# A graph-attention layer on one core: value rows padded to 544 bytes, and a rearranged ramp

## The chip, the cores and the metric

The kernel runs on one core of one Trainium2 chip. The metric is the device time of one execution in microseconds (us); the median of three executions of the kernel before is 277.23 us (277.0 to 277.7).

The engines are named as in the profile: PE is TensorE (matmuls), PEld its weight loads, DVE is VectorE, ACT is ScalarE, POOL is GpSimd, SP is SyncE (it only issues transfers here).

## The reference, cut to what matters

N = 4096 nodes, 128 features. `adj` is a 4096 x 4096 int32 matrix of zeros and ones.

```
h   = max(layernorm(x), 0)
Wh  = h @ W;  s1 = Wh @ a1;  s2 = Wh @ a2
e   = leaky_relu(s1[:, None] + s2[None, :], 0.2)
att = softmax(where(adj > 0, e, -9e15), axis=1)
out = x + elu(att @ Wh)
```

## The kernel before

**The trick.** exp(leaky_relu(s1_i + s2_j)) is a product of a factor of i and a factor of j, one pair of factors where s1_i + s2_j is positive and another where it is negative. So the kernel never forms the exponentials of a 4096 x 4096 matrix. It prepares for every node j two value rows of 129 numbers (`prod`: Wh_j times the factor of either sign, and the factor itself as column 129, which sums to the denominator), and sums them over the neighbours of i with 0/1-like masks: mask A (`V`) holds the edges of one sign, mask B (`BT`) those of the other.

**The value rows.** Each row is kept in f16 as a high part and a remainder, side by side: 2 x 129 = 258 numbers, 516 bytes. `Y[:, s, a, :]` is the row of slot s for mask a (a = 0 for A, 1 for B); on a partition the rows of s = 0, a = 0; s = 0, a = 1; s = 1, a = 0 and so on lie directly behind one another. There are 32 slots of 128 nodes.

**The stream.** The output is made in 8 groups (`w`) of 4 tiles (`b`) of 128 nodes. A tile is two halves (`hf`) of 16 slots, so a group has 8 halves (index `r`), and a half has 16 pairs of matmuls: `sum_a` (line 1127, weights V, moving operand the A row of the slot) and `sum_b` (line 1131, weights BT, moving operand the B row). That is 8 x 8 x 32 = 2048 matmuls of 258 columns. The A sums go to the banks PA0 and TP, the B sums to PB0 and PR, by the parity of b. In the first group the halves run in the order (tile 0, half 0), (1, 0), (0, 1), (1, 1), and then tile by tile, and the first eight slots of the third and fourth half are summed ahead ("quarters").

**What the stream needs.** For each half DVE makes `V` from the loaded int32 tile (`code_edges`, line 452), then `BT = V & signs` (`mask_b`, line 460) and `V = V ^ BT` (`mask_a`, line 464). V and BT are rings of four halves: `code_edges` of a half waits until PE has summed the half four before (`half_summed`). The signs (`T_mem`, one 128 x 512 operation for each slot and group, line 920) come from ACT, a group ahead; for the first group DVE makes four in each half of the slots (`first_signs`, line 500). When a tile is done ACT scales the B sums (`scale_sums`, line 987), DVE adds the A sums (`add_sums`, line 638), and only then may the tile after next use the banks (`sums_read`). SP loads each int32 tile (2 MB) as soon as `code_edges` has read the one before it in that buffer.

**The ramp.** Before the stream, for each group g of 4 slots: statistics of x (DVE, POOL), transposition and projection (PE, lines 1090, 1091, 1111), copy of the transposed tile (`store_hT`, ACT, line 915), exponential factors (`factors`, ACT, line 930), value rows (`scale_rows`, DVE, line 487), high part (`high`, ACT, line 935), remainder (POOL, line 400; the last group DVE, line 611). ACT puts the signs of the first group into the spaces between these by a table (`BEHIND_...`). Two rows of s1 are spread over the partitions by PE and copied to `s1row`: the first by ACT (line 963), the second by DVE (line 597). The other six go through DRAM and come back by a POOL transfer; ACT waits for it before it starts the signs of group 2.

**Beside the stream in the first group.** The mean of all value rows (for nodes without a neighbour) is summed by PE for six of the groups (`sum_rows`, line 1100) and by DVE for the last two (lines 779, 796, 799). The extremes of s2 (lines 606, 607) are turned by PE, spread, and tested (`choose_path`): the flag decides by a branch on every engine whether the fast path may run. On DVE the branch comes after `code_edges(1, 1)` and before the masks of the second half of group 1.

Every engine works its list in the order written; there is no planner.

## Time and profile before

| what | us |
|---|---|
| median of three executions | 277.23 |
| the profiled execution, its own time | 278.07 |
| its span (first to last instruction) | 276.4 |
| PE busy | 265.9 (96%) |
| PE weight loads busy | 231.5 (84%) |
| DVE busy | 246.1 (89%) |
| ACT busy | 192.5 (70%) |
| POOL busy | 43.5 (16%) |
| granted PE clock over the execution, share of full speed | 0.993 |

The span is the part in which engines work; 1.67 us of the execution's own time lie around it. A matmul's busy time overlaps with that of the next one (each record lasts about 0.27 us, and they start 0.11 us apart), so PE's speed is read from starts, not from durations. A row of the timeline gives the start, the duration, engine, line, operation and operands; `x8` merges eight records, and a bracket tells how long the engine sat idle before and what ended it.

### The profile page before, as it was taken

How to read it: one execution, taken by the hardware profiler on the slowest of the kernel's cores; microseconds unless marked ns; L12 is line 12 of the kernel's file. 1: busy time of each engine (PE TensorE's matmuls, PEld its weight loads, DVE VectorE, ACT ScalarE, POOL GpSimd, SP SyncE). 2: the span in 40 equal slices, each digit the busy share in tenths (PEclk: the TensorE clock that was granted, in tenths of full speed). 3: DMA queues.
4: the chain of work that ended last, by engine and by line, in shares of the span. 5: the costliest groups of instructions: out<-in, count | busy, mean ns of one | idle time of the engine just before them, and what ended most of it. 6: DMA issues, size and time to landing. Idle time of an engine off the chain costs nothing.

```text
span 276.4 us, 6634 instructions
## 1 busy us (share of the span) xinstructions
PE 265.9 (96%) x2303; PEld 231.5 (84%) x2303; DVE 246.1 (89%) x501; ACT 192.5 (70%) x335; POOL 43.5 (16%) x68
## 2 busy tenths in 40 slices
PE   7999999899899999999999999999999999999991
PEld 5888988788788888888888888888888888888880
DVE  4799999999799999987999789978997899789983
ACT  2589997997999877787778777877787778001020
POOL 4389992110000100010001000100010000100000
PEclk9999999999999999999999999999999999999997
DMA  7999808089988897888788868898888878100100
GB/s 216 418 437 429 339 0 306 0 302 420 413 311 321 331 376 285 322 337 289 285 311 337 299 273 303 308 337 303 289 318 330 301 249 330 81 2 0 40 19 26
DMA packets 7527, 73.19 MB, mean 265 GB/s; under 512 B 903, under 2 KB 1557, under 8 KB 3029
## 3 DMA queue, kind: packets, MB, share of 16 engines
q1 hardware_dynamic: 6624, 69.47, 66.7%
q0 software_dynamic: 736, 3.42, 3.2%
q8 instruction: 10, 0.16, 0.2%
q10 hardware_dynamic: 148, 0.07, 0.1%
q14 instruction: 9, 0.07, 0.1%
HBM read 70.85 MB, written 2.11 MB: 264 GB/s over the span
## 4 chain that ended last, share of the span: by engine, by line
PE 81%; DVE 10%; issue 4%; DMA 2%; ACT 1%; DVEq 1%; ACTq 0%
PE PR L1131 18%; PE TP L1127 18%; PE PB L1131 18%; PE PA L1127 17%; DVE V L452 3%; DVE BT L460 2%; DMA BT<-in_W 2%; PE PB L1100 2%; PE TP L1091 2%; PE TP L1090 2%; PE PJ L1111 1%; PE PT L1111 1%; DVE V L464 1%; PE PA L1122 1%; PE PJ L1062 1%
## 5 line engine op out<-in xcount | busy, mean ns | idle before, releaser
L920 ACT ACTIVATE T_mem<-s1row,s (+1 forms) x248 | 156.2, 710 | 2.7 <-issue 2.3
L1127 PE MATMUL PA<-Y,V 128*128 128x258 f16 x512 | 115.4, 272 | 1.8 <-issue 1.0
L1131 PE MATMUL PB<-Y,BT 128*128 128x258 f16 x512 | 115.5, 273 | 0.0
L1127 PE MATMUL TP<-Y,V 128*128 128x258 f16 x512 | 113.7, 272 | 0.0
L1131 PE MATMUL PR<-Y,BT 128*128 128x258 f16 x512 | 113.6, 273 | 0.0
L452 DVE TENSOR_SCALAR V<-adj_sb 128x2048 uint8<-128x2048 int32 x64 | 78.8, 1231 | 12.9 <-PE PR L1131 8.8
L1127 PEld LDWEIGHTS PA<-Y,V 128*128 128x128 fp8e4 x512 | 50.1, 98 | 9.6 <-issue 2.3
L1127 PEld LDWEIGHTS TP<-Y,V 128*128 128x128 fp8e4 x512 | 50.1, 98 | 7.4 <-issue 0.2
L1131 PEld LDWEIGHTS PB<-Y,BT 128*128 128x128 fp8e4 x512 | 49.5, 97 | 7.5
L1131 PEld LDWEIGHTS PR<-Y,BT 128*128 128x128 fp8e4 x512 | 49.5, 97 | 7.5
L460 DVE TENSOR_TENSOR BT<-V,T_mem 128x512 int32<-128x512 int32 x62 | 42.8, 691 | 1.7 <-ACT T_mem L920 1.5
L464 DVE TENSOR_TENSOR V<-V,BT 128x512 int32<-128x512 int32 x62 | 43.2, 696 | 0.3
L418 POOL DMA_DIRECT2D out<-scratch x7 | 7.6, 1091 | 193.2 <-DVE scratch L672 193.2
L987 ACT ACTIVATE WhM<-PR,E 128x258 f32<-128x258 f32 x16 | 7.6, 472 | 24.1 <-PE PR L1131 24.0
L987 ACT ACTIVATE WhM<-PB,E 128x258 f32<-128x258 f32 x16 | 7.6, 473 | 22.4 <-PE PB L1131 22.4
L400 POOL TENSOR_TENSOR Y<-WhM,Y 128x258 f16<-128x258 f32 x28 | 21.6, 803 | 0.0
L996 ACT ACTIVATE scratch<-scratch 128x128 f32<-128x128 f32 x4 | 1.2, 310 | 15.2 <-DVE scratch L694 12.2
L374 POOL TENSOR_TENSOR rstd<-rstd,minushalf 128x4 f32<-128x4 f32 x8 | 10.1, 1268 | 0.6
L431 DVE BATCH_NORM_STATS2 stats<-x_sb 128x6 f32<-128x128 f32 x32 | 6.9, 277 | 3.6 <-DMA x_sb<-in_x 3.6
L935 ACT ACTIVATE Y<-WhM 128x1032 f16<-128x1032 f32 x8 | 8.5, 1068 | 1.7 <-DVE WhM L487 1.6
L1091 PE MATMUL TP<-negident,mv 128*128 128x128 f32 x48 | 9.3, 275 | 0.0
L1090 PE MATMUL TP<-ident,x_sb 128*128 128x128 f32 x48 | 9.3, 275 | 0.0
(131 smaller groups left out, 187.5 us busy)
## 6 DMA issues: line engine op xcount, KB each, us to landing
adj_sb<-in_adjT SPq DMA_DIRECT2D x30, 2048.0 KB, 7.8
adj_sb<-in_adjT SPq DMA_DIRECT2D x4, 1024.0 KB, 10.2
x_sb<-in_x SPq DMA_DIRECT2D x8, 256.0 KB, 4.8
out<-scratch POOLq DMA_DIRECT2D x7, 256.0 KB, 3.1
s1row<-s_rows POOLq DMA_DIRECT2D x1, 1536.0 KB, 10.7
out<-scratch SPq DMA_DIRECT2D x4, 64.0 KB, 2.2
BT<-in_W ACTq DMA_DIRECT2D x1, 64.0 KB, 4.5
BT<-in_a ACTq DMA_DIRECT2D x2, 0.5 KB
```

The source lines that it names most:

```text
L374: pool.tensor_tensor(rstd[:, slots(w)], rstd[:, slots(w)], minushalf[:, slots(w)], ALU.pow).then_inc(rstd_ready, 1)
L400: pool.tensor_tensor(Y[:, g * B + b, :, C:2 * C], prod[:, g % RING, b], Y[:, g * B + b, :, 0:C], ALU.subtract).then_inc(y_ready, 1)
L452: dve.tensor_scalar(V[:, r % R, :], adj_sb[:, b, hf * HC:(hf + 1) * HC], 0.0, float(EDGE), ALU.is_gt, ALU.mult).then_inc(v_ready, 1)
L460: dve.tensor_tensor(half_words(BT, r), half_words(V, r), signs, ALU.bitwise_and).then_inc(bt_ready, 1)
L464: dve.tensor_tensor(half_words(V, r), half_words(V, r), half_words(BT, r), ALU.bitwise_xor).then_inc(at_ready, 1)
L920: act.activation(T8[:, (w + 1) % 2, s, :], s1row[:, bass.ds(w * GC, GC)], ACT.Sign, bias=s12[:, s, 1:2]).then_inc(signs_ready, count)
L935: act.activation(y_half(g, 0), prod[:, g % RING], ACT.Copy).then_inc(high_ready, 1)
L987: act.activation(partB[:, b, :], PB[b % 2][:, 0:2 * C], ACT.Copy, scale=E[:, 1, bass.ds(w * B + b, 1)]).then_inc(partB_ready, 1)
L1090: nc.tensor.matmul(TP[:, b * P:(b + 1) * P], x_sb[:, s, :], ident[:, :], start=True, stop=False)
L1091: t = nc.tensor.matmul(TP[:, b * P:(b + 1) * P], mv[:, s, 0:1].to_broadcast([P, P]), negident[:, :], start=False, stop=True)
L1127: return nc.tensor.matmul(PA[b % 2][:, 0:2 * C], fp8_slot(V, r, s % HS), Y[:, s, 0, :], start=s == 0, stop=s == S - 1)
L1131: return nc.tensor.matmul(PB[b % 2][:, 0:2 * C], fp8_slot(BT, r, s % HS), Y[:, s, 1, :], start=s == 0 and not beside, stop=s == S - 1)
```

## The change

**Padding.** A value row takes 272 places of f16 (544 bytes) in place of 258; the matmuls still read 258.

**Startup.** W is loaded ahead of a1 and a2. PE's filler matmuls (`keep_busy`) are 5 and 0 in place of 4 and 3 around the spreading of a1 and a2. The first transposition waits for its four tiles one at a time. The spreading of a1's product, and the factors of group 0, change places with their neighbours on ACT.

**Ramp.** DVE makes 4 and 2 of the first signs (before 4 and 4), the first four in two pairs with `read_s12(5)` between them; ACT makes two more. The second row of s1 is copied by ACT behind `high(4)`. `code_edges(0, 3)` moves from group 6 to group 7 of the loop. The masks of the two quarters, and of the two remainders, are one operation for both halves. The extremes of s2 are taken behind these masks, and turned by PE after the third half in place of the second.

**The last two groups' part of the mean.** DVE's multiplications and additions go; in their place the inverse factors (8 columns) are scaled and split into two f16 parts (three small operations), PE sums the eight finished value rows with them as weights of 2 columns (`sum_late_rows`, after the sixth half), DVE copies the 2 x 258 result, and PE adds its parts with two matmuls.

**Order at the branch.** DVE makes the masks of the second half of group 1 (and the edges of the third) ahead of the branch; the loop starts one half later. ACT makes 8 (before 10) signs of group 1 ahead of the first `scale_sums`.

```diff
+    YC = 2 * C + 14
...
-        Y = sb("Y", [P, S, 2, 2 * C], f16)
+        Y = sb("Y", [P, S, 2, YC], f16)
...
-    DVE_SIGNS = 4
+    DVE_SIGNS = (4, 2)
...
                 if g == 4:
                     negate_s2(3)
-                    first_signs(3, 1)
+                    first_signs(3, 1, 0, 0, DVE_SIGNS[0] // 2)
...
+                if g == 4:
+                    first_signs(3, 1, 0, DVE_SIGNS[0] // 2, DVE_SIGNS[0])
...
-                if g == 5:
-                    dve.wait_ge(row_done, 2)
-                    dve.tensor_copy(s1row[:, GC:2 * GC], p_row).then_inc(row_stored[1], 1)
-                if g == 6:
+                if g == 7:
                     code_edges(0, 3)
-                if g == 7:
-                    quarter_masks(2)
-                    quarter_masks(3)
+                    quarter_masks()
             negate_s2(7)
...
-            first_signs(7, 2)
+            first_signs(7, 2, 0, B - DVE_SIGNS[1])
...
-            masks_behind_quarter(2)
-            masks_behind_quarter(3)
+            masks_behind_quarters()
+
+            dve.wait_ge(s12_ready, G)
+            dve.tensor_reduce(mm[:, 0:1], s12[:, :, 1], AX.X, ALU.max).then_inc(mm_step, 1)
+            dve.tensor_reduce(mm[:, 1:2], s12[:, :, 1], AX.X, ALU.min, negate=True).then_inc(mm_step, 1)
...
-            dve.wait_ge(y_ready, S)
-            for k in range(2):
...
-                dve.tensor_tensor(last_rows(k), last_rows(k), per_slot(invf[:, G - 2 + k, :], D), ALU.mult).then_inc(rows_step, 1)
...
+            dve.tensor_scalar(late, late, 2.0 ** 14, MAX_F16, ALU.mult, ALU.min).then_inc(pieces_step, 1)
+            dve.tensor_copy(inv16[:, :, 0], late).then_inc(pieces_step, 1)
+            dve.tensor_tensor(inv16[:, :, 1], late, inv16[:, :, 0], ALU.subtract).then_inc(pieces_step, 1)
             add_sums(0, 1)
-            dve.wait_ge(rows_step, 2)
-            dve.tensor_tensor(last_rows(0), last_rows(0), last_rows(1), ALU.add).then_inc(rows_step, 1)
-            for k, n in enumerate((2, 1)):
-                dve.wait_ge(rows_step, 3 + k)
-                dve.tensor_tensor(last_rows(0)[:, 0:n, :], last_rows(0)[:, 0:n, :], last_rows(0)[:, n:2 * n, :],
-                                  ALU.add).then_inc(rows_step, 1)
             code_edges(0, 6)
             masks(0, 6)
             choose_path()
+            dve.wait_ge(late_summed, 1)
+            dve.tensor_copy(rowsum[:, :], p_late).then_inc(rowsum_ready, 1)
...
             code_edges(1, 1)
...
             dve.wait_ge(mean_ready, 2)
+            step(1, 1, False)
 
             dve.wait_ge(flag_ready, 1)
             usual = dve.value_load(flag[0:1, 0:1], min_val=0, max_val=1)
...
+            act.dma_start(W_sb[:, :], W[:, :]).then_inc(w_loaded, 16)
             for a, v in enumerate((a1, a2)):
                 act.dma_start(a_row[0:1, a * D:(a + 1) * D], v.unsqueeze(0)).then_inc(a_loaded, 16)
-            act.dma_start(W_sb[:, :], W[:, :]).then_inc(w_loaded, 16)
...
-            BEHIND_FACTORS = {2: (0, 2), 3: (3, 5), 4: (7, 9), 5: (11, 12), 6: (19, 21), 7: (23, 24)}
-            BEHIND_COPY = {3: (5, 6), 4: (9, 10), 5: (16, 18), 6: (21, 22), 7: (24, 25)}
-            BEHIND_HIGH = {2: (2, 3), 3: (6, 7), 4: (10, 11), 5: (18, 19), 6: (22, 23), 7: (25, 28)}
+            BEHIND_FACTORS = {2: (0, 2), 3: (3, 4), 4: (7, 9), 5: (11, 12), 6: (19, 20), 7: (23, 24)}
+            BEHIND_COPY = {3: (4, 6), 4: (9, 10), 5: (16, 18), 6: (20, 22), 7: (24, 27)}
+            BEHIND_HIGH = {2: (2, 3), 3: (6, 7), 4: (10, 11), 5: (18, 19), 6: (22, 23), 7: (27, 30)}
...
+                if g == ROWS + 2:
+                    act.wait_ge(row_done, 2)
+                    act.activation(s1row[:, GC:2 * GC], p_row, ACT.Copy).then_inc(row_stored[1], 1)
...
-            signs(1, 0, 10)
+            signs(1, 0, 8)
...
-            keep_busy(PJ[:, 0, :], 4)
+            keep_busy(PJ[:, 0, :], 5)
             pe.wait_ge(a_loaded, 32)
             nc.tensor.matmul(PR[:, 0:2 * D], ones[0:1, :], a_row, start=True, stop=True).then_inc(a_spread, 1)
-            keep_busy(PJ[:, 0, :], 3)
...
+            def sum_late_rows():
+
+                pe.wait_ge(pieces_step, 3)
+                pe.wait_ge(y_ready, S)
+                for k in range(LATE * B):
+                    t = nc.tensor.matmul(p_late, inv16[:, k, :], Y[:, S - LATE * B + k, 0, 0:2 * C], start=k == 0,
+                                         stop=k == LATE * B - 1)
...
+                    if first and r == R + 1:
+                        sum_late_rows()
```

## Rows read from the trace of the kernel before

**Rows 1.** The page's first part: busy time, share of the span, instructions.

```profile
PE 265.9 (96%) x2303; PEld 231.5 (84%) x2303; DVE 246.1 (89%) x501; ACT 192.5 (70%) x335; POOL 43.5 (16%) x68
```

**Rows 2.** Busy time in one stretch: each engine's us, then PE clock, DMA share, GB/s.

```profile
102.00:130.60 28.60, 28.60 (x259) 24.89 (x257) 25.59 (x43) 22.10 (x38) 1.18 (x1) 1.00 0.86 315
```

**Rows 3.** Timeline of PE, 148 to 151 us: start, duration, line, operands.

```profile
148.68 0.27 PE L1127 MATMUL TP<-Y,V 128*128 128x258 f16 x1
...
150.35 0.27 PE L1131 MATMUL PR<-Y,BT 128*128 128x258 f16 x1
150.47 0.27 PE L1127 MATMUL TP<-Y,V 128*128 128x258 f16 x1
150.57 0.27 PE L1131 MATMUL PR<-Y,BT 128*128 128x258 f16 x1
```

**Rows 4.** Timeline of PE: the stream's first matmul and its two long gaps.

```profile
38.31 0.27 PE L1127 MATMUL PA<-Y,V 128*128 128x258 f16 x1
...
52.72 0.27 PE L1131 MATMUL PR<-Y,BT 128*128 128x258 f16 x1
54.03 0.27 PE L1127 MATMUL PA<-Y,V 128*128 128x258 f16 x1 [1.03 <-issue]
...
72.50 0.27 PE L1131 MATMUL PB<-Y,BT 128*128 128x258 f16 x1
73.57 0.27 PE L1127 MATMUL PA<-Y,V 128*128 128x258 f16 x1 [0.80 <-DVE V L464]
```

**Rows 5.** Timeline of DVE: the operations that the change touches, and two ends.

```profile
34.88 0.68 DVE L597 COPY s1row<-PA 128x512 f32<-128x512 f32 x1
...
42.87 0.84 DVE L519 TENSOR_TENSOR BT<-V,T_mem 128x256 int32<-128x256 int32 x1
...
45.14 1.66 DVE L500 TENSOR_SCALAR T_mem<-s1row,stats 128x512 int8<-128x512 f32 x4
...
52.04 1.29 DVE L779 TENSOR_TENSOR WhM<-WhM,invf 128x512 f32<-128x512 f32 x2
...
53.45 0.48 DVE L638 SCALAR_TENSOR_TENSOR WhM<-PA,E,WhM 128x258 f32<-128x258 f32 x1
...
57.45 0.68 DVE L796 TENSOR_TENSOR WhM<-WhM 128x512 f32<-128x512 f32 x1
58.17 0.76 DVE L799 TENSOR_TENSOR WhM<-WhM 128x256 f32<-128x256 f32 x2
...
61.62 0.21 DVE L621 TENSOR_SCALAR ok<-mmB,shift 128x1 f32<-128x1 f32 x1
...
70.99 0.69 DVE L460 TENSOR_TENSOR BT<-V,T_mem 128x512 int32<-128x512 int32 x1 [1.53 <-ACT T_mem L920]
...
270.50 0.74 DVE L712 SCALAR_TENSOR_TENSOR WhM<-TP,E,WhM 128x129 f32<-128x129 f32 x2 [0.64 <-PE TP L1127]
```

**Rows 6.** Timeline of ACT: last transposition's copy, last high part, signs, a scaled sum.

```profile
36.69 0.58 ACT L915 ACTIVATE T_mem<-TP 128x512 f32<-128x512 f32 x1
...
42.90 1.08 ACT L935 ACTIVATE Y<-WhM 128x1032 f16<-128x1032 f32 x1 [1.61 <-DVE WhM L487]
...
46.42 6.22 ACT L920 ACTIVATE T_mem<-s1row,s 128x512 int8<-128x512 f32 x10
...
69.18 5.01 ACT L920 ACTIVATE T_mem<-s1row,s  x8 [1.98 <-issue]
74.10 0.46 ACT L987 ACTIVATE WhM<-PR,E 128x258 f32<-128x258 f32 x1
```

**Rows 7.** The chain that ended last, near its start: start, us, what.

```profile
0.87 0.53 ACTq L902
...
1.69 4.52 DMA BT<-in_W
```

**Rows 8.** Timeline of PE: one kind of transposition, early and three us later.

```profile
8.03 1.06 PE L1081 MATMUL TP<-ident,scratch 128*128 128x128 f32 x4
...
11.31 0.66 PE L1081 MATMUL TP<-ident,scratch 128*128 128x128 f32 x4
```

142 lines of the change are left out of this document (76 added, 66 removed).

## The prediction, made before the changed kernel ran

> **What bounds the kernel now.** I read the page's busy shares first [rows 1]: PE is busy 96% of the span, but DVE 89%, so either could set the end. The busy time by stretches settles it for the middle [rows 2]: in 28.6 us PE is never idle while DVE works 25.59 us and ACT 22.10 us. So in the steady part PE alone sets the pace, with 3.0 us of room on DVE and 6.5 us on ACT in each group.
>
> Then PE's starts. In a half that begins at 148.68 us, the seventeenth matmul starts at 150.47 us [rows 3]: 1.79 us for 16, or 111.9 ns each. Over the whole stretch from 73.57 us (the matmul with number 288 of the stream, counted from 0: nine halves of 32 are done) to its end near 270.2 us, which I place from the DVE operation at 270.50 us that waits for it [rows 4, 5], it is 1760 matmuls in some 196.7 us, 111.8 ns each. 258 columns at 2.4 GHz (granted clock 1.00 [rows 2]) would be 107.5 ns.
>
> The third reading is the timeline of PE between 38 and 74 us [rows 4]. The stream starts at 38.31 us and should reach matmul 288 at 38.31 + 288 x 0.1118 = 70.5 us; it does at 73.57 us. Of the 3.06 us lost, 1.20 us lie in the gap at 52.72 (1.31 less 0.11), 0.96 us in the gap at 72.50, and most of the rest in small matmuls between halves. In both long gaps PE waits for DVE: for `add_sums(0, 0)`, which ends at 53.93 us [rows 5], and for the masks of half (1, 1), which DVE starts at 70.99 us, behind the branch, after 1.53 us without work [rows 5]. The profile puts that idle time down to ACT's signs, but ACT had been idle since 69.18 - 1.98 = 67.2 us [rows 6], so the signs were done; the branch is what is left. So the ramp's end is set by DVE, with ACT close behind it (its ten signs end at 46.42 + 6.22 = 52.6 us [rows 6], and `scale_sums` for the addition at 53.45 us follows them), and everything after 73.57 us by PE.
>
> **The padding.** What would aligned rows give? The steps between starts in [rows 3] are 0.12, then 0.10. The view rounds to 0.01 us, so a shown 0.10 is truly below 110 ns, and a shown 0.12 above it. I counted the 196 steps from 129.79 to 151.69 us in that view by the matmul they belong to. Value row k starts at 516 k bytes, which is 0, 4, 8 or 12 bytes past a multiple of 16 in turn; the row of an even slot for mask A is the one at 0 (150.47 us is slot 8 of its half, counted from 148.68 us as slot 0). Its 49 steps read 0.11 (39 times), 0.10 (8) and 0.12 (2): mean 108.8 ns. The 147 steps of the other three read 0.11 (107 times) and 0.12 (40), never 0.10: mean 112.7 ns. So one matmul in four is cheap, and it is the one whose moving row starts at a multiple of 16 bytes. With 544 bytes to a row all do. Rounding leaves about 1 ns; I take 109.2 ns for all, the value that makes one short and three of 112.6 give 111.8. The saving is 2.6 ns a matmul: 1760 x 2.6 = 4.5 us behind matmul 288. Bounds: 107.5 ns (the columns alone, -7.6 us) and, if the short step belonged to something else with a period of four (mask and slot parity also select the weights' address), 111.8 ns (0), or 112.7 ns for all (+1.6 us). I hold to 109.2 since it is read from the same matmul with the same operands.
>
> The Trainium skill weighs in twice, and both speak for less. "TensorE: Matmul & The Clock Gate", section on the wait of 56 against 53.3 ns, gives a warm start-to-start of N / 2.4 plus about 2.5 ns; that is 110.0 ns for 258 columns, and by it the padding saves 1.8 ns x 1760 = 3.1 us. The trace has steps below 110, so I hold it a little pessimistic. "SBUF — State Buffer", the note on cachelines, says that each access that crosses to a new 16-byte line pays. 516 bytes touch 33 such lines from any of the four starts, so counting lines the padding would save nothing; the unequal steps speak against that.
>
> Can the others follow? A group of 256 matmuls shrinks from 28.6 to 28.0 us; DVE's 25.59 us and ACT's 22.10 us [rows 2] still fit. Transfers move 315 GB/s at 0.86 of their time now; 2% more is asked. At the very end DVE waited 0.64 us for PE's last sum [rows 5]; that half's work behind it and the 6 us from there to the end of the span stay. Seven halves earlier gained 0.6 us, so this cover is used up but not exceeded.
>
> **Startup.** W's transfer is issued at 1.69 us behind those of a1 and a2, the first of them at 0.87 us [rows 7]. It goes first now: 0.8 us earlier at best. The transpositions behind it also need DVE's normalised rows, and these depend on POOL's power; I take 0.5 us, between 0 and 0.8.
>
> **Ramp, ACT.** It is the fullest engine until 46 us, so what it gains and loses is traced first. It gains the 0.5 us of startup and loses a copy like the one in [rows 6] for the second row (0.6 us): `factors(6)` stays where it is. One sign instead of two ahead of the last `store_hT` brings that from 36.69 us [rows 6] to 36.1 us (a sign is 5.01 / 8 = 0.63 us or 6.22 / 10), so the last projection and the stream start 0.55 us earlier: 37.75 us. Then come the two signs that DVE had, +1.25 us; but `high(7)` waits 1.61 us for DVE's last value rows [rows 6], and this is where they go: the signs of group 1 start at 46.42 - 1.61 + 1.25 = 46.1 us.
>
> **Ramp, DVE.** Removed: the row copy (0.68), two of the four signs at 45.14 (0.83), 1.29 for line 779, 0.68 + 0.76 for lines 796 and 799 [rows 5]. Joined masks: 4 operations of 256 columns between 42.87 and 44.9 us become 2 of 512 (0.69 each, as line 460 in [rows 5]): -0.6, and as much work again behind the remainder: -0.2. Added: three tiny operations like line 621 (0.2 each) and the copy of 2 x 258 from PSUM, at most what line 638 takes for 258 columns (0.48): +1.1. Sum: -3.9 us. `code_edges(0, 3)` only moves: ahead of it the last value rows are ready about 1.4 us earlier, behind it the quarter masks are ready at 44.1 us as now. PE wants them at 37.75 + 64 x 0.1092 = 44.7 us. Nothing else is queued between that a wait could hurt: SP's load of tile (1, 1) goes 1.6 us later (its issue hangs on `code_edges(0, 3)`), and DVE reads that tile only behind the masks of (1, 1); POOL's remainders keep their order.
>
> **Walking through the two gaps.** First gap: the masks of half (2, 0), done by 52.04 us now [rows 5], are done at 50.6 us (0.83 for the signs, 0.8 for the joined masks, less 0.2 for the extremes of s2), but `add_sums(0, 0)` needs ACT's `scale_sums`, which comes behind 8 signs in place of 10: 46.1 + 8 x 0.62 = 51.1, plus 0.46, the mean's 0.25 and the addition's 0.4: 52.25 us. PE asks at 37.75 + 128 x 0.1092 + 0.2 (its two transpositions) = 51.9. A gap of 0.4 remains of 1.2. PE then adds its own new work, eight matmuls of 258 columns, 8 x 0.11 = 0.9 us, which stand in PE's path since it isn't starved there any more, and some 0.3 us of small ones. Matmul 320 (the third half of group 1): 37.75 + 320 x 0.1092 + 0.4 + 0.2 + 0.9 + 0.3 = 74.5 us. The second gap: of DVE's 3.9 us, 0.7 turn into waiting for `factors(6)`, 0.9 into waiting for `scale_sums(0, 0)`, 0.9 for the late sums and the steps between; 1.4 are left. DVE reached its branch at 70.99 - 1.53 = 69.46 us [rows 5], and is there at 68.1. The masks of (1, 1) and the edges in them (0.69 + 1.2 + 0.6) now come first: 70.5 us, while PE asks at 71.0: gone. But what was behind it is now late next: the masks of the third half follow the branch, 70.5 + 1.5 + 2.5 = 74.5 us, and the next bank needs `add_sums(0, 3)`, behind ACT's `scale_sums` at 74.10 us [rows 6]. That one stands behind 32 signs, ACT's own branch and 8 more signs (67.2, then 69.18 to 74.2 us [rows 6]), a chain which starts 0.3 us earlier than now, and gains at most 0.6 us where it waited for the rows from DRAM. So it is 74.2 or less + 0.46 + 0.4 = 75.0 us. Three engines arrive within 0.5 us of each other. Before, matmul 320 started at 73.57 + 32 x 0.1118 = 77.15 us. I take 75.0: -2.1 us; bounds 0 (ACT's chain comes later by what it took over, 0.6 + 1.25 us) and -3.0 (every gap gone, and only PE's own work added).
>
> **Sum.** Behind matmul 320 there are 1728 matmuls: -4.4 us. With -2.1 us: -6.5 us. The profiled execution took 278.07 us, so 271.6 us for its like; the median of the runs is 0.84 us below it, so 277.23 - 6.5 = 270.7 us.
>
> **Rivals.**
> - *Padding works, ramp gives nothing* (0.13): ACT, with the copy and two signs more, holds `scale_sums(0, 3)` at 76 us or later. For it: from 46.42 to 74.10 us ACT has no pause but its branch. Against: the 1.61 us before, which hold the new work. -4.4 us: 272.8 us.
> - *The matmul settles at 110 ns* (0.10): 2048 x 0.8 ns back, about +1.5 us: 272.2 us. The page named above has this as its rule.
> - *The short step is not the row's start* (0.10): the padding does nothing, as counting lines would have it. Only the ramp gains, -2.0: 275.2 us. For it: weights' addresses have the same period. Against: weights are loaded beside the matmuls, 231.5 us for 2303 [rows 1], 101 ns each, inside the 112.
> - *Slower: the clock rises late* (0.06). The same transposition x4 is shown with 1.06 us at 8.03 us and with 0.66 us at 11.31 us [rows 8], so PE's pace rises between. The change takes three filler matmuls from before it and adds one, and leaves PE idle about half a microsecond while W comes. If the rise fails to come until the stream is under way, all of the ramp's PE work from 13 to 37 us doubles, up to 24 us. It decides from 13 us of delay on, as half of that is 6.5; 14 to 24 us later would give 278 to 283 us. Against: PE's work is otherwise dense from 1.5 us on. The same page says that activity releases the throttle; it would count the missing fillers against the change.
> - The forecast itself: 0.61.
>
> **How the numbers follow.** What counts as no change is 0.3% (0.8 us), 276.4 to 278.1 us. Forecast and the first three rivals are faster: 0.94. The clock's case is split: 0.02 for a delay of 11 to 14 us (no change), 0.04 for more (slower). The forecast's own range is 269.3 (ramp -3.0, 109.0 ns) to 271.8. The range for 8 in 10 takes in the first two rivals: 269.3 to 273.4 us.
>
> **What would show it.** Starts of PE in the middle of the stream: 16 matmuls in 1.75 us and no difference by slot; 16 in 1.79 would refute the padding. The first matmul of the stream at 37.75 us; matmul 288 at 71.0, matmul 320 at 75.0. No DVE idle at the branch ahead of masks of (1, 1). ACT's `scale_sums` at 51.1 and about 74 us. A busy DVE of at most 25.6 us in a group of 28.0, still waiting for PE at `code_edges`. The prediction is wrong if DVE stops waiting there, if PE's gaps reappear after 75 us, or if `scale_sums(0, 3)` comes at 76 us.

## The result: 274.38 us where 270.7 was forecast

| | before | after |
|---|---|---|
| median, six executions each (us) | 277.01 (276.79 to 277.7) | 274.38 (273.63 to 274.77) |
| the profiled execution, its own time | 278.07 | 274.6 |
| its span | 276.4 | 272.9 |

The ratio is 0.989, with an interval of 0.9871 to 0.9908: the change makes the kernel faster by 2.6 us at the median (1.1%), by 3.5 us between the two profiled executions, of which before's lies 1.0 us above its median. The forecast was 6.5 us, and its range, up to 273.4 us, ended 1.0 us short of the median.

**The steady part.** The page's busy line of the kernel after, and the busy time in a stretch of 28.08 us (the columns of [rows 1] and [rows 2]):

```profile
PE 263.6 (97%) x2309; PEld 233.2 (85%) x2309; DVE 243.8 (89%) x493; ACT 194.2 (71%) x338; POOL 43.3 (16%) x68
...
102.00:130.08 28.08, 28.08 (x258) 24.98 (x256) 25.39 (x43) 22.04 (x38) 1.19 (x1) 1.00 0.84 308
```

PE is still never idle there, and DVE's 25.39 us and ACT's 22.04 fit into the shorter stretch, as forecast. How much shorter a matmul became is read from two starts far apart, 128 matmuls from each other: in the kernel after

```profile
149.48 0.27 PE L1149 MATMUL PR<-Y,BT 128*128 128x258 f16 x1
...
163.56 0.27 PE L1149 MATMUL PR<-Y,BT 128*128 128x258 f16 x1
```

and in the kernel before

```profile
149.46 0.27 PE L1131 MATMUL PR<-Y,BT 128*128 128x258 f16 x1
...
163.77 0.27 PE L1131 MATMUL PR<-Y,BT 128*128 128x258 f16 x1
```

14.08 us against 14.31: 110.0 ns a matmul against 111.8. The forecast had 109.2.

**The ramp on PE.** Timeline of PE after: the stream's first matmul, every gap up to its matmul 320 (the row at 76.99 us), and one near the end. The rows of before are in [rows 4].

```profile
38.87 0.27 PE L1145 MATMUL PA<-Y,V 128*128 128x258 f16 x1
...
45.80 0.27 PE L1149 MATMUL PR<-Y,BT 128*128 128x258 f16 x1
46.30 0.28 PE L1145 MATMUL PA<-Y,V 128*128 128x258 f16 x1 [0.23 <-DVE V L527]
...
51.66 0.27 PE L1220 MATMUL PT<-ident,s 128*24 128x128 f32 x1
51.77 0.27 PE L1221 MATMUL PT<-ident,mm 128*2 128x128 f32 x1
...
57.05 0.27 PE L1149 MATMUL PB<-Y,BT 128*128 128x258 f16 x1
57.25 0.38 PE L1225 MATMUL PT<-mmD,ones 2*128 2x2 f32 x2
57.56 0.28 PE L1145 MATMUL PA<-Y,V 128*128 128x258 f16 x1
...
60.98 0.27 PE L1149 MATMUL PB<-Y,BT 128*128 128x258 f16 x1
61.19 1.04 PE L1118 MATMUL PJ<-Y,inv 128*2 128x258 f16 x8
62.16 0.28 PE L1145 MATMUL TP<-Y,V 128*128 128x258 f16 x1
...
65.58 0.27 PE L1149 MATMUL PR<-Y,BT 128*128 128x258 f16 x1
65.78 0.71 PE L1232 MATMUL PT<-scratch,ones 2*128 2x128 f32 x4
66.42 0.28 PE L1145 MATMUL TP<-Y,V 128*128 128x258 f16 x1
...
76.99 0.27 PE L1145 MATMUL TP<-Y,V 128*128 128x258 f16 x1
...
263.44 0.27 PE L1149 MATMUL PR<-Y,BT 128*128 128x258 f16 x1
263.90 0.49 PE L1149 MATMUL PR<-Y,BT 128*128 128x258 f16 x3 [0.18 <-DVE V L470]
```

Both long stalls of [rows 4] are gone, as forecast. Yet matmul 320 starts at 76.99 us and did at 77.15 before: the ramp, meant to give 2.1 us, gave 0.2. What stands against them: the stream starts at 38.87, 0.56 us later than before (and 1.12 later than forecast); PE waits 0.39 us for the quarter masks (45.80 to 46.30, less a step of 0.11); and four pieces of PE's own small work stand in its path, each read as the distance between the stream's matmuls around it less 0.11: two transpositions 0.22, the spreading of the extremes 0.40, the eight late matmuls 1.07, the mean's four 0.73. That is 2.42 us where the forecast had 0.2 + 0.9 + 0.3. Not all of it is new. The kernel before has the transpositions too, and the spreading and the mean's last step like this:

```profile
57.69 0.38 PE L1206 MATMUL PT<-mmD,ones 2*128 2x2 f32 x2
...
65.24 0.38 PE L1210 MATMUL PT<-WhM,ones 128*128 128x128 f32 x2
```

They cost it 0.22, 0.40 and 0.22 us, so what PE got in addition is the 1.07 of the late matmuls and 0.51 for the mean.

**DVE and ACT.** Timeline of DVE after; brackets give idle time and what ended it:

```profile
43.15 1.64 DVE L458 TENSOR_SCALAR V<-adj_sb 128x2048 uint8<-128x2048 int32 x1
...
45.55 0.69 DVE L527 TENSOR_TENSOR V<-V,BT 128x512 int32<-128x512 int32 x1
...
52.90 0.48 DVE L638 SCALAR_TENSOR_TENSOR WhM<-PA,E,WhM 128x258 f32<-128x258 f32 x1
...
62.26 0.41 DVE L802 COPY scratch<-PJ 2x258 f32<-2x258 f32 x1 [1.18 <-PE PJ L1118]
...
69.62 0.69 DVE L466 TENSOR_TENSOR BT<-V,T_mem 128x512 int32<-128x512 int32 x1
70.23 1.22 DVE L458 TENSOR_SCALAR V<-adj_sb 128x2048 uint8<-128x2048 int32 x1
...
260.18 0.29 DVE L729 SCALAR_TENSOR_TENSOR scratch<-scratch,WhM 128x128 f32<-128x128 f32 x1 [0.84 <-POOLq L426]
...
267.68 0.74 DVE L712 SCALAR_TENSOR_TENSOR WhM<-TP,E,WhM 128x129 f32<-128x129 f32 x2 [0.19 <-PE TP L1145]
```

and of ACT, its scaled sums around the first gap and at the branch:

```profile
52.10 0.46 ACT L997 ACTIVATE WhM<-PB,E 128x258 f32<-128x258 f32 x1
...
68.72 5.01 ACT L923 ACTIVATE T_mem<-s1row,s  x8 [0.57 <-issue]
73.63 0.46 ACT L997 ACTIVATE WhM<-PR,E 128x258 f32<-128x258 f32 x1
```

The quarter masks end at 46.24 us (forecast 44.1). The edges of `code_edges(0, 3)` now stand ahead of them (43.15, 1.64 us). The masks of half (1, 1) start at 69.62 with no idle time ahead of them (before: 70.99 after 1.53 idle [rows 5]). DVE's time at the branch is gone, but 1.18 us of it came back as a wait for PE's new late sums. ACT's 73.63 is 0.47 earlier than in [rows 6], within the 0.6 allowed.

**The account**, from 276.4 to 272.9 us of span: ramp -0.16 (77.15 to 76.99); from there to the DVE operation that takes the last sum, 193.35 us before (270.50 [rows 5]) and 190.69 after, -2.66, of which the 1728 matmuls are -3.06 and the gap behind 263.44 us, where DVE had waited 0.84 us for POOL's output transfer, +0.35; from there to the end 5.9 us before and 5.2 after, -0.7. These last two are not the change's doing as far as the traces show: none of the other 17 profiles has the gap, and from the last matmul's start to the end of the span all 18 take between 5.6 and 6.3 us, in no order that follows the edits (before 6.3, after 5.6, e2 with the changed ramp 6.0, e5 with the old one 5.6).

### The profile page after: what moved, and what is told of

The parts are those of the page before. It is cut to its first block, busy times and chain, and to the rows that moved or that the text cites. A ratio compares the mean times of both kernels' runs of the same rounds, so it can differ in the third digit from the quotient of the medians.

```text
span 272.9 us, 6638 instructions
## 1 busy us (share of the span) xinstructions
PE 263.6 (97%) x2309; PEld 233.2 (85%) x2309; DVE 243.8 (89%) x493; ACT 194.2 (71%) x338; POOL 43.3 (16%) x68
## 3 DMA queue, kind: packets, MB, share of 16 engines
HBM read 70.85 MB, written 2.11 MB: 267 GB/s over the span
## 4 chain that ended last, share of the span: by engine, by line
PE 78%; DVE 11%; issue 4%; ACT 3%; DMA 3%; ACTq 0%; DVEq 0%; POOLq 0%
PE PA L1145 18%; PE TP L1145 18%; PE PR L1149 18%; PE PB L1149 18%; DVE V L458 2%; DMA out<-scratch 2%; DVE BT L466 1%; ACT T_mem L923 1%; DMA BT<-in_a 1%; DVE V L470 1%; PE PT L1129 1%; DVE T_mem L506 1%; ACT WhM L935 1%; PE PJ L1072 1%; DVE fr L489 1%
## 5 line engine op out<-in xcount | busy, mean ns | idle before, releaser
L1145 PE MATMUL PA<-Y,V 128*128 128x258 f16 x512 | 113.7, 273 | 0.2 <-DVE V L527 0.2
L1149 PE MATMUL PB<-Y,BT 128*128 128x258 f16 x512 | 113.6, 273 | 0.0
L1149 PE MATMUL PR<-Y,BT 128*128 128x258 f16 x512 | 112.0, 273 | 0.2 <-DVE V L470 0.2
L1145 PE MATMUL TP<-Y,V 128*128 128x258 f16 x512 | 112.1, 273 | 0.0
L1149 PEld LDWEIGHTS PB<-Y,BT 128*128 128x128 fp8e4 x512 | 50.1, 98 | 6.2
L406 POOL TENSOR_TENSOR Y<-WhM,Y 128x258 f16<-128x258 f32 x28 | 22.4, 833 | 0.0
L380 POOL TENSOR_TENSOR rstd<-rstd,minushalf 128x4 f32<-128x4 f32 x8 | 8.9, 1118 | 0.6
## 6 DMA issues: line engine op xcount, KB each, us to landing
s1row<-s_rows POOLq DMA_DIRECT2D x1, 1536.0 KB, 10.8
```

Of the source, the lines that this page charges most:

```text
L380: pool.tensor_tensor(rstd[:, slots(w)], rstd[:, slots(w)], minushalf[:, slots(w)], ALU.pow).then_inc(rstd_ready, 1)
L406: pool.tensor_tensor(Y[:, g * B + b, :, C:2 * C], prod[:, g % RING, b], Y[:, g * B + b, :, 0:C], ALU.subtract).then_inc(y_ready, 1)
L1145: return nc.tensor.matmul(PA[b % 2][:, 0:2 * C], fp8_slot(V, r, s % HS), Y[:, s, 0, 0:2 * C], start=s == 0, stop=s == S - 1)
L1149: return nc.tensor.matmul(PB[b % 2][:, 0:2 * C], fp8_slot(BT, r, s % HS), Y[:, s, 1, 0:2 * C], start=s == 0 and not beside, stop=s == S - 1)
```

## The experiments

Three questions were open: why a matmul settles at 110.0 ns and not 109.2; whether padding and ramp act each as the accounts say; and what took the ramp's two microseconds. Medians are in us, with their range and number; each is set beside the kernel before, run on the same chip (medians 277.01 to 277.14). e3 to e6 have one execution each, and so no interval.

### Each part alone

`e1_pad_only`, the kernel before with 544-byte rows (a ring of normalised rows is halved to make room, as in the change):

```diff
-    HR = 4
+    HR = 2
-        Y = sb("Y", [P, S, 2, 2 * C], f16)
+        Y = sb("Y", [P, S, 2, 2 * C + 14], f16)
```

> The kernel before with value rows of 544 bytes and nothing else (the ring h_sb has two places in place of four, which makes room). Theory A (a matmul costs by where its own moving row starts): PE's starts in the stream are 110.0 ns apart at every slot, as in the changed kernel, so 1.77 ns x 1760 matmuls behind the ramp = -3.1 us, 273.9 us. Theory B (padding needs the rearranged ramp, since DVE sets the pace until 73 us and the end): less than -2 us, with DVE waits gone and PE gaps in the stream.

Measured 274.12 (273.81 to 274.43, 4), ratio 0.9888 (0.9868 to 0.9908), span 272.4: 3.0 us below before's 277.1, as theory A has it. Behind the ramp the padding gives its 1.77 ns a matmul; within the ramp it gives nothing (35.25 us from the stream's start to matmul 288, and 35.26 before), as both stalls grow (1.42 us ahead of matmul 128 and 1.12 ahead of 288, from 1.20 and 0.96) and PE still waits there for the same work of DVE.

`e2_ramp_only`, the kernel after with its rows unpadded:

```diff
-    YC = 2 * C + 14
+    YC = 2 * C
```

> The changed kernel with value rows of 516 bytes again. If the ramp gave next to nothing, as the trace of the changed kernel reads (matmul 320 of the stream starts at 76.96 us against 77.15 us): -0.2 to -1.2 us, 276.0 to 277.0. If the ramp gave what was predicted and the loss lies elsewhere: -2 us, 275.2. Steps of PE 109 to 113 ns again, mean 111.8.

Measured 277.4 (276.97 to 278.27, 10), ratio 1.0013 (1.0 to 1.0026). That is 0.3 us above before, where a gain of at least 0.2 was expected; its matmul 320 starts at 76.82 us, 0.33 earlier than before's. So the padding is the whole gain, and the rearranged ramp is worth nothing: the ramp's account above holds, and isn't an accident of one profile.

### What a matmul pays for

Three more lengths and one shifted start, all on the kernel before with `HR = 2` (in e4 the writes of the rows are shifted by the same two places):

```diff
+        Y = sb("Y", [P, S, 2, 2 * C + 6], f16)          # e3: 528 bytes
+        Y = sb("Y", [P, S, 2, 2 * C + 8], f16)          # e5: 532 bytes
+        Y = sb("Y", [P, S, 2, 2 * C + 2], f16)          # e6: 520 bytes
-                return nc.tensor.matmul(PA[b % 2][:, 0:2 * C], fp8_slot(V, r, s % HS), Y[:, s, 0, :],
+                return nc.tensor.matmul(PA[b % 2][:, 0:2 * C], fp8_slot(V, r, s % HS), Y[:, s, 0, 2:2 + 2 * C],   # e4: 544, read from byte 4
```

> The kernel before with rows of 528 bytes: every start is a multiple of 16 bytes, every second one not of 32. Theory A16 (a multiple of 16 is enough): all steps 110.0 ns. Theory A32 (32 is needed): two steps of four are longer, mean above 111.

> The kernel before with rows of 544 bytes of which the matmuls read from byte 4 on: every start is 4 bytes past a multiple of 16 and of 32. Theory A (own start): every step is long, about 112.5 ns. Theory C (what costs is that successive rows start at different places within 16 bytes, which also explains why an aligned row between others stepped 109.2 and not 110.0): all steps 110.0 ns.

> The kernel before with value rows of 532 bytes: as in the kernel before, the start moves by 4 bytes within 16 from one row to the next, but 16 bytes lie between the end of a row and the start of the next, so no 16-byte line holds parts of two rows. Theory P (a change of position within 16 bytes costs): steps as before, mean 111.8 ns. Theory S (a row that begins in the line in which the one read just before ended costs): all steps 110.0 ns.

> The kernel before with rows of 520 bytes: starts 0 and 8 bytes past a multiple of 16 in turn; the row at 8 begins in the line in which the row at 0 ends, the next one begins in a line of its own. Theory S: one step of two is long, mean about 111.2 ns. Theory P: every step is long, mean 112 or more.

Measured: 274.05, 273.78, 274.3 and 275.98. The timeline of PE of 532 bytes, then of 520, 128 matmuls apart as above:

```profile
149.51 0.27 PE L1131 MATMUL PR<-Y,BT 128*128 128x258 f16 x1
...
163.59 0.27 PE L1131 MATMUL PR<-Y,BT 128*128 128x258 f16 x1
```

```profile
149.18 0.27 PE L1127 MATMUL TP<-Y,V 128*128 128x258 f16 x1
149.28 0.28 PE L1131 MATMUL PR<-Y,BT 128*128 128x258 f16 x1
149.40 0.27 PE L1127 MATMUL TP<-Y,V 128*128 128x258 f16 x1
149.51 0.28 PE L1131 MATMUL PR<-Y,BT 128*128 128x258 f16 x1
...
163.71 0.28 PE L1131 MATMUL PR<-Y,BT 128*128 128x258 f16 x1
```

14.08 us, and 14.20 with steps of 0.10 and 0.12 by turns. Set against where a row begins:

| bytes to a row | starts past a multiple of 16 | rows that begin in the 16-byte line in which the one before ended | ns a matmul, mean of 128 |
|---|---|---|---|
| 516 (before, e2) | 0, 4, 8, 12 | 3 of 4 | 111.8 |
| 520 (e6) | 0, 8 | 1 of 2 | 110.9 |
| 532 (e5) | 0, 4, 8, 12 | none | 110.0 |
| 528 (e3), 544 (e1, after) | 0 | none | 110.0 |
| 544 from byte 4 (e4) | 4 | none | 110.0 |

The row's own alignment, on which the forecast was built, costs nothing on the whole: 532 bytes have all four starts and are as fast as 544. The halved ring isn't it either, as e2 has it and 111.8 ns. The third column orders all eight kernels: PE reads row after row as they lie in memory, and a row that begins in the 16-byte line in which the last one ended costs its matmul 1.9 ns (520 bytes: 0.94 over one half) to 2.4 ns (516: 1.8 over three quarters). The single steps say the same. In the unrounded trace the steps from the start of a row that shares a line to the next start are 112.5 to 112.9 ns on average, in 516 and in 520 bytes alike, and those from a row that doesn't are 109.1 to 109.2. (That the bytes between two rows decide, 0 or 4 against 12 and more, would not tell the rows of one kernel apart.) Why it costs that isn't shown; that this shared line decides is.

It also tells why 109.2 was wrong. The one short step in four was real, but it isn't the price of a clean matmul: behind a long step, 0.8 ns is made up. A step is the distance of two starts, and a single one can lie off the settled value in either direction: with 532 bytes, where no row shares a line, the four steps are 110.0, 111.3, 109.1 and 109.6 ns by turns (theory S had expected 110.0 for each), and their mean is 110.0. With 528 and 544 bytes every step is 110.0.

### PE's own new work

`e7_one_late_matmul` issues one of the eight late matmuls and one of the mean's two; `e8_no_pool_remainders` has POOL fill zeros where it made the remainders:

```diff
-                for k in range(LATE * B):
+                for k in range(1):
...
-                        for k in range(2):
+                        for k in range(1):
```

```diff
-                    pool.tensor_tensor(Y[:, g * B + b, :, C:2 * C], prod[:, g % RING, b], Y[:, g * B + b, :, 0:C],
-                                       ALU.subtract).then_inc(y_ready, 1)
+                    pool.memset(Y[:, g * B + b, :, C:2 * C], 0.0).then_inc(y_ready, 1)
```

> The changed kernel with one of the eight matmuls of the late rows and one of the two that add its parts (it leaves seven of eight slots out of the late part of the mean). If PE's own added work stands in its path and nothing else binds there: 7 x 0.11 + 0.2 = 1.0 us earlier, 273.3 us. If DVE or ACT sets the pace behind it all the same: 0 to -0.3 us, and PE has a gap of its length behind the place.

> The changed kernel with POOL writing zeros in place of the remainders of the value rows of the first seven groups (it leaves the remainders out). Theory D (DVE's operations in the ramp are stretched when POOL's subtractions run beside them, and this is what keeps the stream's start at 38.9 us): line 458 takes 1.2 us each in the ramp in place of up to 1.69, the first four signs 2.0 us in place of 2.9, and the stream starts about 1 us earlier; time -1 us. Rival (ACT or PE sets that start): starts within 0.3 us of 38.9, no change of the time.

e7, which leaves seven of the eight last slots out of the mean: 272.85 (272.76 to 273.77, 4), ratio 0.985 (0.9834 to 0.9867), apart from the kernel after's 0.9871 to 0.9908. The late matmuls cost the stream 0.30 us in place of 1.07, the mean's 0.51 in place of 0.73: 0.99 us less. From the stream's start to matmul 320 it takes 37.13 us in place of 38.12, again 0.99 less, and 1.5 at the median: this work stands in PE's path at its full price.

e8, which leaves the remainders of seven groups out: 273.34 (272.63 to 273.75, 4), ratio 0.9861 (0.9838 to 0.9884), 1.0 us below after, with overlapping intervals. The wait for the quarter masks is gone. But the stream starts at 38.83 us, where theory D had it 1 us earlier than 38.87, and the edges of DVE beside POOL's fills did not get faster. DVE, then POOL, of e8:

```profile
20.35 2.16 DVE L457 TENSOR_SCALAR V<-adj_sb 128x2048 uint8<-128x2048 int32 x1
```

```profile
20.35 1.07 POOL L406 MEMSET Y<- 128x258 f16 x4
```

The edges take 1.20 us alone; starting together with four fills that run back to back for 1.07 us they take 0.96 more (and 2.15 us beside the next four fills, at 24.94). So what holds DVE up is not the subtraction as such but POOL's series, and for about its whole length.

### The startup

`e9_pad_and_startup` is e1 with the changed startup; `e10_old_startup` is the kernel after with the old one:

```diff
+            act.dma_start(W_sb[:, :], W[:, :]).then_inc(w_loaded, 16)
             for a, v in enumerate((a1, a2)):
                 act.dma_start(a_row[0:1, a * D:(a + 1) * D], v.unsqueeze(0)).then_inc(a_loaded, 16)
-            act.dma_start(W_sb[:, :], W[:, :]).then_inc(w_loaded, 16)
...
-            keep_busy(PJ[:, 0, :], 4)
+            keep_busy(PJ[:, 0, :], 5)
...
-            keep_busy(PJ[:, 0, :], 3)
...
-                else:
-                    pe.wait_ge(h_ready, B)
+                    if not w:
+                        pe.wait_ge(h_ready, b + 1)
```

(and `spread_wa(0)` and `factors(0)` moved, below; e10 is the same diff the other way round.)

> The kernel before with rows of 544 bytes and the changed startup (W first, fillers, order on ACT), nothing of the ramp. Theory as predicted: 0.5 us below the padding alone (274.1), so 273.6 us. Theory N (the 0.8 us that W wins are lost in the waits behind it and to PE's slower pace before its clock rises): 274.1, within 0.2 us; the second projection of PE starts no earlier than with the padding alone at the same moment of the clock's rise.

> The changed kernel with the startup of the kernel before. Theory R (the arrangement of the ramp puts DVE's operations where POOL holds it up): line 458's second one still takes 1.7 us and the split signs 2.9 us, time within 0.3 us of the changed kernel (274.4). Theory U (the 0.2 us that the startup shifts POOL against DVE are the cause): they take 1.2 and 2.1 us, the stream starts about 0.8 us earlier, 273.6.

e9: 275.83 (274.99 to 276.22, 6), ratio 0.9947 (0.993 to 0.9964), against e1's 0.9868 to 0.9908. e10: 273.49 (272.98 to 273.59, 4), ratio 0.9864 (0.9847 to 0.988), span 271.8. The startup, forecast at -0.5, costs 1.7 us in the old ramp and 0.9 in the new one. This 0.9 is the medians' difference, and the intervals of e10 and after overlap; in the traces e10 is 1.12 us earlier both at the stream's start and at matmul 320. Two experiments on e1 split it: `e13_factors_first` moves only `factors(0)` on ACT, `e14_w_first` only W and the fillers.

```diff
-            store_hT(1)
             factors(0)
+            store_hT(1)
```

```diff
+            act.dma_start(W_sb[:, :], W[:, :]).then_inc(w_loaded, 16)
...
-            act.dma_start(W_sb[:, :], W[:, :]).then_inc(w_loaded, 16)
-            keep_busy(PJ[:, 0, :], 4)
+            keep_busy(PJ[:, 0, :], 5)
-            keep_busy(PJ[:, 0, :], 3)
```

> The kernel before with rows of 544 bytes and factors(0) ahead of store_hT(1) on ACT, the rest of the startup as before. Theory O (this order makes POOL's subtractions of the first group start earlier against DVE, so that DVE's fr operation at 18.8 us meets one): line 452's second operation takes 1.7 us, the four signs 2.9 us, the stream starts 1 us or more later, time 275.2 to 275.9. Rival (the order alone does nothing; it is W's early arrival): 1.2 and 2.1 us, 274.1.

> The kernel before with rows of 544 bytes, W loaded first and the fillers 5 and 0, ACT's order as before. Theory O: line 452's second operation takes 1.2 us, time 274.1 or up to 0.4 us less. Rival: 1.7 us and 275.2 to 275.9.

e13: 275.68 (274.72 to 275.99, 4), ratio 0.9935 (0.9913 to 0.9958): the order alone costs 1.6 us against e1. e14: 275.15 (274.06 to 275.19, 4), 0.9914 (0.9891 to 0.9936), 1.0 above e1 at the median, not told apart from it by its interval; its edges take 1.20 us, as theory O has it, but its time is above what that theory gave. The two parts add to more than the 1.7 us of both together, so they are not separate costs.

How an order on ACT reaches PE is read around 20 us. DVE and POOL of the kernel after:

```profile
18.75 0.53 DVE L489 TENSOR_TENSOR fr<-WhM,rstd 128x8 f32<-128x8 f32 x1
...
20.54 1.69 DVE L458 TENSOR_SCALAR V<-adj_sb 128x2048 uint8<-128x2048 int32 x1
```

```profile
19.49 1.01 POOL L380 TENSOR_TENSOR rstd<-rstd,minushalf 128x4 f32<-128x4 f32 x1
20.47 3.49 POOL L406 TENSOR_TENSOR Y<-WhM,Y 128x258 f16<-128x258 f32 x4
```

and of the kernel before:

```profile
18.79 0.13 DVE L483 TENSOR_TENSOR fr<-WhM,rstd 128x8 f32<-128x8 f32 x1
...
20.18 1.20 DVE L452 TENSOR_SCALAR V<-adj_sb 128x2048 uint8<-128x2048 int32 x1
```

```profile
19.71 1.70 POOL L374 TENSOR_TENSOR rstd<-rstd,minushalf 128x4 f32<-128x4 f32 x1
20.68 3.06 POOL L400 TENSOR_TENSOR Y<-WhM,Y 128x258 f16<-128x258 f32 x4
```

Before, the edges start at 20.18, within POOL's power; they keep their 1.20 us and POOL's power, 1.01 us otherwise, takes 1.70. After, the tiny `fr` meets a subtraction of POOL and takes 0.53 in place of 0.13, so the edges start later, and POOL, whose power is done in 1.01 us, has begun the next subtraction at 20.47: now the edges take 1.69. Against a subtraction (or e8's fills) it is the start that counts: DVE's edges, begun behind or with it, are longer by what POOL still had to run less 0.1 us (0.49 for 0.61 here, 0.44 for 0.55 at 43.15 us, 0.96 for 1.07 in e8), and a subtraction begun while the edges run takes 1.62 us in place of 0.63 to 0.68. The power gives way in either order: it began 0.47 us ahead of the edges at 20.18, and ended with them; the next one, begun 0.11 us behind the edges of 23.87, takes 1.96 us. (The Trainium skill, "GPSIMD Engine Reference", section "1. Specifications", says that GpSimd shares its SBUF interfaces with VectorE, and that it contends with DVE instructions in a 2-port perf mode or with two SBUF inputs; `fr` has two inputs, and its 0.53 us agree, while no row tells the mode of the edges, which have one.) All kernels, in the order of the stream's start:

| kernel | startup | PE's first projection, start and us | `fr`, us | edges, start and us | stream starts |
|---|---|---|---|---|---|
| e16 | old | 9.56 1.05 | 0.13 | 19.45 1.20 | 37.62 |
| e4 | old | 9.64 1.06 | 0.13 | 19.49 1.20 | 37.63 |
| e10 | old | 9.76 1.05 | 0.13 | 19.65 1.20 | 37.75 |
| e6 | old | 9.76 1.06 | 0.12 | 19.64 1.20 | 37.81 |
| e3 | old | 9.82 1.06 | 0.13 | 19.71 1.20 | 37.88 |
| e1 | old | 9.89 1.06 | 0.12 | 19.76 1.20 | 37.92 |
| e15 | old | 10.21 1.06 | 0.13 | 19.93 1.20 | 38.02 |
| e5 | old | 10.29 1.21 | 0.13 | 20.14 1.20 | 38.27 |
| e2 | new | 9.64 1.06 | 0.52 | 20.04 1.67 | 38.30 |
| before | old | 10.35 1.06 | 0.13 | 20.18 1.20 | 38.31 |
| e12 | old | 10.53 1.06 | 0.13 | 20.25 1.20 | 38.43 |
| e8 | new, POOL fills | 10.03 1.70 | 0.13 | 20.35 2.16 | 38.83 |
| after | new | 9.97 1.56 | 0.53 | 20.54 1.69 | 38.87 |
| e14 | old order, W first | 10.64 1.44 | 0.13 | 20.75 1.20 | 38.92 |
| e7 | new | 10.01 1.90 | 0.53 | 20.93 1.68 | 39.25 |
| e11 | new | 9.99 1.92 | 0.54 | 20.93 1.69 | 39.26 |
| e9 | new | 10.00 1.55 | 0.54 | 20.57 1.69 | 39.65 |
| e13 | new order alone | 10.15 1.42 | 0.53 | 20.58 1.69 | 39.67 |

Two things come out. In the six kernels with ACT's new order and POOL's subtraction, `fr` takes 0.52 to 0.54 and the edges 1.67 to 1.69; in all others with that subtraction 0.12 to 0.13 and 1.20. That is 0.9 us on DVE before 23 us. A third meeting follows: in the old ramp the four signs at 29.12 us take 2.92 us in e9 and 2.93 in e13, and 2.09 to 2.11 in before and in e1, 0.8 us more. In the new ramp, which reads s2 between the two pairs, the four take from the first start to the last end 2.93 us in after and 2.75 with the old startup (e10), so only 0.2 more; with this the startup costs less there. And in seven of the eight kernels with any of the new startup, the eight matmuls of the first projection take 1.42 to 1.92 us where nearly all with the old one have 1.05 or 1.06: PE's pace rises later in these executions, that is, the distance of its starts falls later from 0.21 to 0.11 us. PE had indeed started on W earlier (the row at 9.97, before 10.35), but ended together with before: 11.53 against 11.41. The profile's granted clock reads 1.00 in each microsecond from 7 to 12 of both, so the durations alone show this.

```profile
9.97 1.56 PE L1129 MATMUL PT<-Wext,T_mem 128*128 128x130 f32 x8
11.36 0.60 PE L1090 MATMUL TP<-ident,scratch 128*128 128x128 f32 x4
```

The second row has before's at 11.31 us beside it [rows 8]: the time won at W is gone by then. What makes the pace rise when it does was not settled. By single starts, PE's first at the full pace lies at 7.8 to 10.5 us in the ten kernels with the old startup, at 10.8 in e13, and at 11.0 to 11.7 in six of the seven with W first (e2: 9.6). Those seven, and no other, leave PE idle for 0.5 to 0.7 us at 4 us, as the forecast had feared; that this idle time is the cause was not tested, and e5 and e13 are late without it. Fillers alone aren't it, since e13, with the old ones, has 1.42 us.

### Undoing the late sums

`e11_mean_on_dve` puts the mean of the last two groups back on DVE, behind `add_sums(0, 1)`; `e12_best_of_both` also has the old startup and before's placing of signs, row copy and `code_edges(0, 3)`, with the joined masks and the new order at the branch:

```diff
-                    if first and r == R + 1:
-                        sum_late_rows()
...
+            dve.wait_ge(y_ready, S)
+            for k in range(2):
...
+                dve.tensor_tensor(last_rows(k), last_rows(k), per_slot(invf[:, G - 2 + k, :], D), ALU.mult).then_inc(rows_step, 1)
```

> The changed kernel with the last two groups' part of the mean on DVE as before, but behind add_sums(0, 1) in place of ahead of add_sums(0, 0). If PE's added work (eight matmuls and the wider last step, 1.4 us) stands in the path and DVE has the room that it shows as a wait of 1.18 us for it: 0.7 to 1.2 us below the changed kernel, 273.4. If DVE becomes the bound again: gaps of PE between 60 and 77 us, 274 or more.

> As the last one (mean on DVE), and the startup, the four signs in one piece, the row copy on DVE and the place of code_edges(0, 3) as in the kernel before; padding, joined masks, two signs moved to ACT and the masks ahead of the branch stay. If the ramp's rearrangement up to 40 us costs what the traces show (stream 0.3 us later at the same clock): 0.3 us below the last one, 273.1; if its row copy and signs help: above it.

e11: 273.62 (273.3 to 274.49, 4), 0.9871 (0.9854 to 0.9887), not told apart from the kernel after. e12: 273.21 (272.7 to 273.38, 4), 0.9854 (0.9837 to 0.987). PE of e11 behind the sixth half:

```profile
62.83 0.27 PE L1139 MATMUL TP<-Y,V 128*128 128x258 f16 x1 [1.19 <-DVE V L471]
```

PE's 1.07 us of late matmuls are back as 1.35 us of waiting for masks (61.37 to 62.83): the multiplications stand ahead of `masks(0, 6)`. So the mean on DVE must not stand there. `e15_late_mean_on_dve` puts the products behind `choose_path` and the sums behind `masks(0, 7)`, with PE's step one half later than in before and the old startup; `e16_late_mean_old_ramp` has before's placing of signs, copy and edges as well:

```diff
-                    if first and r == R + 2:
-                        pe.wait_ge(rowsum_ready, 1)
+                    if first and r == R + 3:
+                        pe.wait_ge(rows_step, 5)
```

> The changed kernel with the old startup, and the late part of the mean on DVE as in e11, but its products behind choose_path and its sums behind the masks of half (3, 1), PE's step for it one half later. If the forecast's account of the ramp holds once PE does no added work and DVE isn't held up early: matmul 320 starts at 75.2 us or before, gaps of PE after 55 us under 0.5 us together, 272.5 us. If DVE is the bound whatever the order: a gap of over 1 us remains, 273.2.

> As e15, with the four signs in one piece, the row copy on DVE, code_edges(0, 3) and ACT's table as in the kernel before (two signs more on ACT). If these new places help by what they took off DVE (0.7 us) less ACT's share: 0.2 to 0.5 us above e15. If they cost: below it.

e15: 272.78 (272.26 to 273.18, 5), 0.9837 (0.9822 to 0.9852). e16: 272.65 (272.32 to 273.45, 5), 0.9847 (0.9828 to 0.9866). Both beat the kernel after, by 1.6 and 1.7 us at the median, and are not told apart from each other. PE of e15:

```profile
45.44 0.28 PE L1140 MATMUL PA<-Y,V 128*128 128x258 f16 x1 [0.22 <-DVE V L528]
...
67.48 0.39 PE L1224 MATMUL PT<-WhM,ones 128*128 128x128 f32 x2
68.57 0.27 PE L1140 MATMUL PA<-Y,V 128*128 128x258 f16 x1 [0.70 <-DVE V L471]
```

What is left of the stalls are two waits for DVE's masks: the quarter masks, as in the kernel after (45.44 less 44.95 for the matmul ahead, less a step: 0.38 us), and 0.70 us ahead of group 1, where less than 0.5 was expected. The quarter's wait belongs to the place of `code_edges(0, 3)`: the kernels that have it in group 7 and POOL's subtractions (after, e2, e7, e10, e11, e15) wait there for 0.28 to 0.39 us, and e12 and e16, which have it back in group 6, do not, though those edges take 1.58 us there too. DVE has no idle time between 60 and 75 us in e15: its work is the limit of this stretch now, and a further rearrangement there without taking work off DVE has little left to find.

## Why the prediction was wrong, step by step

Two terms of the sum failed. The padding's 2.6 ns a matmul measured 1.8 (1.4 us of the miss), and the ramp's -2.1 us measured -0.2 (1.9 us), since the stream starts late and PE has more small work than the sum held.

- **What bounds the kernel**: right. PE alone in the steady part, DVE in both long gaps; the idle time at DVE's branch was the branch (with the masks ahead of the branch they start at 69.62 us, without idle time, and DVE has none up to 75 us).
- **The padding, its kind**: right that three in four matmuls paid for where rows lie, and that DVE, ACT and the transfers would follow. Wrong that the row's own start decides (e4, e5).
- **The padding, its size**: the term 2.6 ns was mis-sized; it is 1.8. The step that failed is "109.2, the value that makes one short and three of 112.6 give 111.8". 1728 x 0.8 ns = 1.4 us of the miss. (The sum itself is a tenth off: 1728 x 2.6 ns are 4.5 us, not 4.4, and 1760 x 2.6 ns 4.6, not 4.5.) The rule that the prediction quoted from the Trainium skill ("TensorE: Matmul & The Clock Gate", the wait of 56 against 53.3 ns), N / 2.4 + 2.5 ns, gives 110.0 for 258 columns, and 110.0 was measured; its case, the second rival, described this step exactly. The other ("SBUF — State Buffer", the note on cachelines), taken as a count of lines touched, did not: 33 lines either way, and yet 1.8 ns less. The number of lines isn't what these runs differ in, but whether two rows share one.
- **Startup, -0.5**: failed, sign and size. It costs 1.7 us (e9 against e1) and 0.9 (after against e10). The step costed W's transfer and ACT's order by the first engine that waits for them. It left out that DVE and POOL then meet at another moment, 1.69 us for 1.20 and 0.53 for 0.13, and that PE's pace rises at its own time and not with W's arrival.
- **ACT, the stream's start at 37.75**: failed by 1.12 us, from the startup. With the old startup the same ramp starts at 37.75 to the hundredth (e10), though with the startup's half microsecond in the forecast this is partly luck.
- **Quarter masks at 44.1, no gap**: failed; 46.24 and a gap of 0.39. Two rows are behind it. The last value rows were to be ready 1.4 us earlier than before's 42.87 us, and were ready at 43.16, with DVE held up by the late start and by 0.56 us of waiting for ACT's factors. And `code_edges(0, 3)`, put between them and the masks and priced at 1.20, took 1.64 there. That price could have been read before, where the same edges, in their old place, have

```profile
39.47 1.60 DVE L452 TENSOR_SCALAR V<-adj_sb 128x2048 uint8<-128x2048 int32 x1
```

In e8, without POOL's subtractions, and in e12 and e16, with the edges in the old place, the gap isn't there.
- **First gap, 0.4 left**: `scale_sums` came at 52.10 (forecast 51.1) and the addition at 52.90 (before 53.45 [rows 5]), but PE came as late itself, and no gap is left.
- **PE's added work, 0.9 + 0.3 + 0.2**: right that the late matmuls stand in the path (e7), and 1.07 for 0.9; mis-sized in the small ones: the transpositions cost the 0.2, but the spreading of the extremes and the mean's four f32 matmuls 0.40 and 0.73 where 0.3 stood for both. The prediction's own reading of before had left 0.9 us of the 3.06 to small matmuls; 0.62 of it, the spreading and the old mean's step, would have stood in the sum if it had been carried over piece by piece.
- **Second gap**: gone, as forecast, but half (1, 1) begins at 73.47 (matmul 288), not 71.0, so what was costed as late next, the third half, didn't come to bind.
- **The sum**: steady -3.06 (forecast -4.4), ramp -0.16 (forecast -2.1), the gap at 263 us +0.35 and the end -0.7 (forecast 0 both, and both within what differs from execution to execution). For the ramp: 1.12 for the start, 0.39 for the quarter, 1.0 for the small work, 0.26 for the matmuls' size, less 0.4 for the first gap, put matmul 320 at 74.5 + 2.4 = 76.9; the forecast had let ACT's chain hold it at 75.0.
- **The rivals**: the first, "ramp gives nothing", came true in its number (its price 0, e2) with another cause: ACT's `scale_sums(0, 3)` was at 73.63, not 76. It and the second came true together, which no case in the list had: the two would have given 277.23 - 3.1 = 274.1 us. The missed combination, not only a missed term, put the result outside the range. The clock's rival went the other way than its price: a later rise of pace is there, and so is the idle time while W comes, but what is seen of it is 0.5 us on one projection, not 13 us of delay.

## What to carry to other kernels

Keep successive moving rows of a matmul stream from sharing a 16-byte line (12 to 16 bytes of padding were enough), and price the gain by the settled step, not by the shortest step seen. An operation taken off a busy engine and given to the engine that bounds the kernel costs its full time there, plus the break it makes in the stream; look for a place with room on the first engine instead. Ask of every operation that is moved what it cost at its old place. Moving work at the start by a few tenths of a microsecond changes which of DVE's and POOL's operations meet, so it is measured alone and not counted as a gain by its transfer; and where two rivals have separate causes, both together is a case of its own.
